# Cross-attention and a product-key expert layer: six of 32 heads summed by GpSimd, keys folded in column groups, new orders

**Profile.** How to read it: one execution, slowest core, us unless ns; L and a number is a source line. 1 busy time by engine, 2 the same in 40 slices (tenths; PEclk the granted TensorE clock), 3 DMA queues, 4 the chain that set the end, 5 groups by cost and what they waited for, 6 DMA issues and landing times.

```text
span 102.7 us, 1939 instructions; the slowest of 8 cores (100.6 to 102.7 us)
## 1 busy us (share of the span) xinstructions
PE 94.4 (92%) x593; PEld 67.0 (65%) x593; DVE 76.8 (75%) x296; ACT 69.4 (68%) x98; POOL 48.0 (47%) x103
## 2 busy tenths in 40 slices
PE   5819999999999999889989999989999999999991
PEld 2116569899685976535434997739845677688990
DVE  1326499394789689989799999789599995892751
ACT  3105133725376689999998999999997479968000
POOL 1282400002269786889959859916991000026000
PEclk9995899999996699999999999999999999999999
DMA  1989990000000000000000000000000000000000
GB/s 58 227 213 305 293 330 30 6 0 0 0 0 3 6 0 3 0 3 0 0 0 3 6 0 0 26 0 0 0 0 6 0 0 9 20 0 6 0 26 26
DMA packets 2426, 4.13 MB, mean 40 GB/s; under 512 B 240, under 2 KB 1776, under 8 KB 2288
## 3 DMA queue, kind: packets, MB, share of 16 engines
q1 hardware_dynamic: 2128, 3.67, 12.5%
q10 hardware_dynamic: 288, 0.33, 1.1%
HBM read 3.74 MB, written 0.26 MB: 39 GB/s over the span
## 4 chain that ended last, share of the span: by engine, by line
PE 62%; ACT 16%; DVE 9%; DMA 5%; issue 4%; SPq 1%; DVEq 0%; ACTq 0%
PE psum L435 9%; PE psum L425 9%; ACT below L607 6%; PE psum L443 6%; PE psum L470 5%; DMA ctxT<-in_ctxT 5%; PE psum L415 5%; PE psum L370 5%; DVE scores L837 5%; PE psum L356 3%; PE psum L399 3%; PE psum L314 3%; PE psum L286 3%; PE psum L346 3%; ACT simsT L596 3%
## 5 line engine op out<-in xcount | busy, mean ns | idle before, releaser
L607 ACT ACTIVATE below<-psum,best 128x1024 bf16<-128x1024 f32 x32 | 34.7, 1135 | 3.0 <-PE psum L425 3.0
L837 DVE SCALAR_TENSOR_TENSOR scores<-psum,scores 128x1024 f32<-128x1024 f32 x17 | 20.6, 1221 | 5.5 <-PE psum L435 5.0
L425 PE MATMUL psum<-spread,simsT 128*128 128x512 f32 x64 | 23.4, 458 | 0.3 <-DVE scores L837 0.3
L435 PE MATMUL psum<-below,below_ident 128*128 128x512 bf16 x64 | 19.1, 383 | 1.0 <-ACT below L607 1.0
L711 POOL TENSOR_TENSOR probsT<-probsT,wqT 128x1024 f32<-128x1024 f32 x4 | 9.5, 2372 | 17.4 <-ACT probsT L614 17.4
L425 PEld LDWEIGHTS psum<-spread,simsT 128*128 128x128 f32 x64 | 10.9, 190 | 4.7 <-DVE scores L837 1.5
L657 POOL TENSOR_SCALAR var_eps<-mean_var 128x1 f32<-128x1 f32 x8 | 1.5, 190 | 21.0 <-DVE mean_var L733 20.6
L435 PEld LDWEIGHTS psum<-below,below_ident 128*128 128x128 bf16 x64 | 4.5, 98 | 8.3 <-ACT below L607 5.7
L566 ACT ACTIVATE probsT<-psum 128x512 f32<-128x512 f32 x8 | 4.8, 598 | 7.4 <-PE psum L356 7.3
L775 DVE TENSOR_REDUCE peak<-psum 128x8 f32<-128x512 f32 x8 | 5.4, 684 | 5.5 <-PE psum L346 5.5
L470 PEld LDWEIGHTS psum<-up,geluT 128*128 128x128 f32 x64 | 7.9, 192 | 0.9 <-DVE geluT L848 0.4
(11 more groups left out here) (85 smaller groups left out, 179.3 us busy)
## 6 DMA issues: line engine op xcount, KB each, us to landing
wqT<-in_wqT SPq DMA_DIRECT2D x1, 1024.0 KB, 9.0
spread_f<-in_spread SPq DMA_DIRECT2D x1, 512.0 KB, 10.3
downT<-in_downT SPq DMA_DIRECT2D x1, 512.0 KB, 10.1
up<-in_up SPq DMA_DIRECT2D x1, 512.0 KB, 10.6
x_in<-in_x SPq DMA_DIRECT2D x2, 128.0 KB, 4.4
keysT<-in_keysT SPq DMA_DIRECT2D x1, 256.0 KB, 6.2
out<-y_out SPq DMA_DIRECT2D x4, 64.0 KB, 1.5
for_out<-in_for_out ACTq DMA_DIRECT2D x1, 192.0 KB, 4.1
```

Source lines behind the costliest of these rows:

```text
L425: mm = pe.matmul(ps[:, s * BANK:(s + 1) * BANK], simsT[:, t, h, :], spread[:, s * BANK:(s + 1) * BANK], start=True, stop=False, skip_group ...
L435: mm = pe.matmul(bank(b + s), below_ident[:], below[:, b // 2, s * BANK:(s + 1) * BANK], start=False, stop=True, skip_group_check=True)
L607: nc.scalar.activation(below[:, p.bank // 2, :], p.ps[:], ACT.Relu, scale=-1.0, bias=best[:, t, h, TOP - 1:TOP]).then_inc(below_ready[p.ba ...
L837: ins = nc.vector.scalar_tensor_tensor(total, p.ps[:], 0.0, total, ALU.max, ALU.add)
```

**Timings so far.**

| | before |
|---|---|
| time, median of 3 | 104.82 us (104.0 to 104.93) |
| profiled execution, span of its slowest core | 102.7 us (cores 100.6 to 102.7) |
| busy: TensorE, VectorE, ScalarE, GpSimd | 94.4, 76.8, 69.4, 48.0 us |
| share of the chain of waits | TensorE 62%, ScalarE 16%, VectorE 9%, DMA 5% |

**Reference program.**

```python
x = x + attention(layernorm(x), ctx)        # 16 heads of 8, 64 context rows
n = layernorm(x); x_norm = n * rsqrt(mean(n * n) + EPS) * norm_w
q = (x_norm @ wq).reshape(B, T, 8, 2, 128)
sim = einsum('bthpd,hkpd->pbthk', q, keys)  # 8 heads, 2 sides, 32 keys
s1, i1 = top_k(sim[0], 16); s2, i2 = top_k(sim[1], 16)
all_scores = s1[..., :, None] + s2[..., None, :]
final_scores, pk = top_k(all_scores, 16)    # the 16 best of the pairs
hidden = gelu(einsum('btd,bthkd->bthk', x_norm, wd)) * relu(final_scores)
out = x + einsum('bthk,bthkd->btd', hidden, wu)   # wd, wu: rows of 1024 experts
```

**Change tried.** Six pairs of tile and head, (0,7), (1,7), (2,6), (2,7), (3,6) and (3,7), no longer go through TensorE and ScalarE. GpSimd forms all their 1024 sums from the similarities (`outer`), VectorE sets those below the 16th best to zero in place (`mask`), and GpSimd waits meanwhile (`resume`). The first such head of a tile is the start of VectorE's total; a second one (tiles 2 and 3) is turned by TensorE as a third source of the gather. VectorE then adds 16 heads, and ScalarE copies out 10. The keys are folded into the query weights by matmuls that write 32 rows each, and the result is turned by four transposes. The zero matmuls ahead of products are gone (the 7 of the warm-up stay). The context comes in one transfer with the weights for keys and values, at the head of ScalarE's queue. The rounding of the spread matrix moves from ScalarE to GpSimd, a part of the normalisation from GpSimd to VectorE, and the best 8 sums of a head are found in a list of 45 pairs ahead of the 87 candidates. The orders on all engines, the bank table and the split of heads are new.

```diff
-ACT_HEADS = ((1, 4, 6), (1, 4, 6), (1, 4, 6), (1, 4))
-
-DVE_HEADS = tuple(tuple(h for h in range(RH) if h not in a) for a in ACT_HEADS)
-
-DVE_LAST = (3, 5, 2, 0)
-
-OUT_ORDER = (0, 2, 1, 3)
-
+
+PAIRED = [7, 7, 6, 6]
+OUTER = [[7], [7], [6, 7], [6, 7]]
+ALONE = [[4], [4], [4], [4]]
+MORE = [[5, 6], [5, 6], [5], [5]]
+SUMMED = [[1, 0, 2, 3], [2, 1, 0, 3], [0, 2, 3, 1], [3, 0, 2, 1]]
+GATHERS = [2, 2, 3, 3]
...
-    ('attnT', 3): 2, ('kv', 0): 1, ('kv', 1): 3, ('norm', 2): 2, ('pairs', 0, 2): 1, ('pairs', 1, 6): 1,
-    ('pairs', 1, 7): 1, ('pairs', 2, 6): 1, ('probs', 0, 0): 1, ('q', 0): 1, ('q', 1): 1, ('scores', 0, 0): 1,
-    ('sims', 2): 1, ('simsT', 1, 0): 4, ('simsT', 1, 1): 1,
...
-            def make_sim_w(part):
-
+            def fold_keys(part):
 
                 if part == 0:
-                    claim("sim_w")
+                    claim("fold")
                     pe.wait_ge(routing_loaded, 32)
-                for h in (2 * part, 2 * part + 1):
-                    for s in range(2):
-                        at = (2 * h + s) * NK
-                        mm = pe.matmul(bank(PLACES["sim_w",])[:, at:at + NK], wqT[:, 2 * h + s, :], keysT[:, h, s, :],
-                                       start=True, stop=True)
-                if 2 * part + 2 == RH:
-                    give(mm, "sim_w")
+                ps = bank(PLACES["fold",])
+                for n in (2 * part, 2 * part + 1):
+                    for k in range(GROUP):
+                        h, s = (GROUP * n + k) // 2, (GROUP * n + k) % 2
+                        mm = pe.matmul(ps[k * NK:(k + 1) * NK, n * D:(n + 1) * D], keysT[:, h, s, :],
+                                       wqT[:, 2 * h + s, :], start=True, stop=True)
+                if part == 1:
+                    give(mm, "fold")
+
+            def turn_fold():
+                ps = claim("sim_w")
+                was_read("fold")
+                for n in range(HALF_CHUNKS):
+                    mm = pe.transpose(ps[:, n * P:(n + 1) * P], folded[:, n * D:(n + 1) * D], ident)
+                give(mm, "sim_w")
...
             def project_kv(b):
                 ps = claim("kv", b)
                 pe.wait_ge(for_kv_loaded, 16)
-                pe.wait_ge(ctx_loaded, 16)
-                pe.matmul(ps[:, 0:CTX], wkT, ctxT[:, b, 0:CTX], start=True, stop=True)
-                give(pe.matmul(ps[:, CTX:CTX + D], ctxT[:, b, :], wvT, start=True, stop=True), "kv", b)
+                pe.matmul(ps[:, 0:CTX], wkT, ctxT[:, b, :], start=True, stop=True)
+                for half in range(2):
+                    mm = pe.matmul(ps[half * CTX:(half + 1) * CTX, CTX:CTX + D], ctxT[:, b, :], wvT, start=True,
+                                   stop=True)
+                give(mm, "kv", b)
...
+            gathered = {}
+
+            def gather(t, s, h):
+
+                n = gathered[t, s] = gathered.get((t, s), 0) + 1
+                if n == 1:
+                    claim("kept", t, s)
+                if h == TOTAL:
+                    was_read("lowered", t, SUMMED[t][-1])
+                    src = kept_dve(t)
+                else:
+                    src = homes[t, h]
+                    if h in OUTER[t]:
+                        pe.wait_ge(masked[t, h], 1)
+                    elif h == ALONE[t][0] and MORE[t]:
+                        pe.wait_ge(kept_summed[t], len(MORE[t]))
+                    else:
+                        was_read("lowered", t, h)
+                last = n == GATHERS[t]
                 for c in range(HALF_CHUNKS):
                     e = s * BANK + c * P
                     mm = pe.matmul(bank(PLACES["kept", t, s])[:, c * P:(c + 1) * P], src[:, e:e + P], ident,
-                                   is_transpose=True, start=(first and c == 0), stop=last, skip_group_check=True)
-                return mm
-
-            def gather_act(t, s):
-
-                claim("kept", t, s)
-                if len(ACT_HEADS[t]) > 1:
-                    pe.wait_ge(kept_summed[t], len(ACT_HEADS[t]) - 1)
-                else:
-                    was_read("lowered", t, ACT_HEADS[t][0])
-                turn_kept(t, s, kept_act(t, 0), True, False)
-
-            def gather_dve(t, s):
-
-                if not ACT_HEADS[t]:
-                    claim("kept", t, s)
-                was_read("lowered", t, DVE_LAST[t])
-                give(turn_kept(t, s, kept_dve(t), not ACT_HEADS[t], True), "kept", t, s)
+                                   is_transpose=True, start=(n == 1 and c == 0), stop=last, skip_group_check=True)
+                if last:
+                    give(mm, "kept", t, s)
...
             sp.dma_start(x_in[:, 0:BATCH_TILES, :], x_v[0]).then_inc(x_loaded[0], 16)
-            sp.dma_start(for_kv[:], for_kv_in).then_inc(for_kv_loaded, 16)
-            sp.dma_start(ctxT[:], ctxT_in).then_inc(ctx_loaded, 16)
-            for b in range(1, BATCHES):
-                tiles = slice(b * BATCH_TILES, (b + 1) * BATCH_TILES)
-                sp.dma_start(x_in[:, tiles, :], x_v[b]).then_inc(x_loaded[b], 16)
+            sp.dma_start(for_q[:], for_q_in).then_inc(for_q_loaded, 16)
             sp.dma_start(keysT[:], keysT_in).then_inc(routing_loaded, 16)
...
-                act.dma_start(for_q[:], for_q_in).then_inc(for_q_loaded, 16)
+                act.dma_start(for_kv[:], for_kv_in).then_inc(for_kv_loaded, 16)
+                act.dma_start(x_in[:, BATCH_TILES:, :], x_v[1]).then_inc(x_loaded[1], 16)
...
-            def round_spread():
-                act.wait_ge(spread_loaded, 16)
-                nc.scalar.activation(spread[:], spread_f[:], ACT.Identity).then_inc(spread_ready, 1)
+            def copy_fold():
+                p = product(act, "fold")
+                nc.scalar.activation(folded[:], p.ps[:], ACT.Identity).then_inc(p.done, 1)
...
+            def root_in(b):
+                tiles = slice(b * BATCH_TILES, (b + 1) * BATCH_TILES)
+                pool.wait_ge(var_ready[b], 1)
+                nc.gpsimd.tensor_tensor(rstd[:, 0, tiles], var_eps[:, 0, tiles], neg_half[:],
+                                        ALU.pow).then_inc(rstd_ready[b], 1)
+
+            def root_attended(t):
+                pool.wait_ge(var2_ready[t], 1)
+                nc.gpsimd.tensor_tensor(rstd[:, 1, t:t + 1], var_eps[:, 1, t:t + 1], neg_half[:, 0:1],
+                                        ALU.pow).then_inc(rstd2_ready[t], 1)
+
+            def round_spread():
+                pool.wait_ge(spread_loaded, 16)
+                nc.gpsimd.tensor_copy(spread[:], spread_f[:]).then_inc(spread_ready, 1)
...
+            def pair_few(t, q):
+
+                hs = slice(RH // 2 * q, RH // 2 * (q + 1))
+                pool.wait_ge(lists_sorted[q][t], 1)
+                add_rects(few[:, t, hs, :], FEW, t, hs).then_inc(few_ready[q][t], 1)
...
+            def outer(t, h):
+
+                pool.wait_ge(sims_ready[t], 1)
+                shape = [P, NK, NK]
+                nc.gpsimd.tensor_tensor(homes[t, h].rearrange("p (i j) -> p i j", i=NK),
+                                        sims[:, t, h, 0, :].unsqueeze(2).to_broadcast(shape),
+                                        sims[:, t, h, 1, :].unsqueeze(1).to_broadcast(shape),
+                                        ALU.add).then_inc(outer_ready[t, h], 1)
+
+            def resume(t, h):
+
+                pool.wait_ge(masked[t, h], 1)
...
+            def find_first(t, q):
+
+                dve.wait_ge(few_ready[q][t], 1)
+                for h in range(RH // 2 * q, RH // 2 * (q + 1)):
+                    reached[t, h] = step(nc.vector.max(best[:, t, h, :], few[:, t, h, :]))
...
+            def add_rects(dst, rects, t, hs):
+                at = 0
+                n = RH // 2
+                for i0, ni, j0, nj in rects:
+                    a = sorted8[:, t, hs, 0, i0:i0 + ni].unsqueeze(3).to_broadcast([P, n, ni, nj])
+                    b = sorted8[:, t, hs, 1, j0:j0 + nj].unsqueeze(2).to_broadcast([P, n, ni, nj])
+                    ins = nc.gpsimd.tensor_tensor(dst[:, :, at:at + ni * nj].rearrange("p h (i j) -> p h i j", i=ni),
+                                                  a, b, ALU.add)
+                    at += ni * nj
+                return ins
...
+            def find_rest(t, q):
 
                 heads = range(RH // 2 * q, RH // 2 * (q + 1))
+                hs = slice(heads.start, heads.stop)
                 dve.wait_ge(cands_ready[q][t], 1)
                 for h in heads:
-                    reached[t, h] = step(nc.vector.max(best[:, t, h, 0:MAX8], cands[:, t, h, :]))
-                for h in heads:
                     dve.wait_ge(dve_step, reached[t, h])
-                    reached[t, h] = step(nc.vector.match_replace(cands_rest[:, h, :], best[:, t, h, 0:MAX8],
+                    reached[t, h] = step(nc.vector.match_replace(cands_rest[:, h, :], best[:, t, h, :],
                                                                  cands[:, t, h, :], 0.0))
                 for h in heads:
```

(150 more changed lines are left out.)

263 lines of the change are left out of this document (119 added, 144 removed), and 3 rows, old and new, of the table PLACES.

**Predicted.** The prediction took TensorE to bound the kernel nearly all the way, with VectorE the next limit. It took 5.7 + 1 us off TensorE's path, less about 0.7 lost to VectorE: 104.8 - 6 = 98.8 us, range 95.5 to 102.5 us.

**Effect.** The edit cost 8.8% of the run time.

| | before | after |
|---|---|---|
| time, median of 4 | 104.88 us | 113.66 us (112.96 to 113.86) |
| ratio to before | | 1.088, 95% interval 1.081 to 1.094 |
| span of the profiled core | 102.7 us | 112.1 us |
| busy: TensorE, VectorE, ScalarE, GpSimd | 94.4, 76.8, 69.4, 48.0 | 92.1, 87.3, 62.4, 55.4 us |
| chain of waits | TensorE 62%, VectorE 9% | TensorE 43%, VectorE 34% |

The forecast was 98.8 us.

The account below looks back on a forecast made before the run.

Parts of the forecast that it names:

- additions against masks: On VectorE: five fewer additions of 1.22 us against six masks estimated at 1.2 us, about 1 us more.
- The start is worth about 1 us: At the start TensorE waits for the context; bringing it first on another queue was worth about 1 us.
- Taking away the zeros is worth 1.6 us: On TensorE: 15 zero matmuls outside the warm-up at 0.22 us, 3.3 us in all, half taken as gain.
- TensorE and ScalarE are spared some 6 and 8 us: TensorE: six heads' pair and lowering go, about 5.9 us; ScalarE: six maskings, a copy and a rounding, some 8 us.
- GpSimd's idle time takes the six heads: On GpSimd: six outer sums of 2.37 us, 14 us on 48 busy, fit into its idle 55 us.
- The forecast's strongest rival: GpSimd's chain gets late, cuts wait for it, VectorE ends last at about 106.5 us; slower by over 1% given 0.06.

**Why the prediction was wrong.**

**The direction was wrong, and the main cause is one operation that the forecast did not see.** It said 98.8 us; 113.66 us came. The change gives VectorE eight `tensor_scalar` operations that add a margin to the 16th best sums of four heads, SBUF to SBUF, 128x4 elements. They took 1141 ns in the mean, 9.1 us in all, and up to 2.4 us where GpSimd was busy, since such an operation was held until one of GpSimd's ended; with GpSimd idle one took 0.23 us. With this margin added by operations of one element, 0.2 us each, the kernel went from 1.088 to 1.022 of the time before (1.012 by its two shortest executions). A like operation put into the kernel before, with ScalarE waiting for four heads at once, cost 3.6%. The forecast put this term at nothing. The forecast had counted VectorE's work as additions against masks, about 1 us more; its busy time rose by 10.5 us, from 76.8 to 87.3. The masks were sized well: 1.28 us measured, 1.2 estimated.

**"The start is worth about 1 us" was wrong in sign.** It looked only at the transfer of the context, which did come sooner. The same reordering made `for_out` (weights of the output projection) the third transfer of its queue, where it landed after 9.1 instead of 4.1 us, and held TensorE 2.2 us by way of GpSimd and VectorE. With the second half of x put back on the other queue, and the margin added by operations of one element, the ratio was 1.005, against 1.022 with the latter alone (1.012 by two executions): 0.7 to 1.7 points. Swapping only the two transfers in the change as it was made it 1.097, as x then took the bad place.

**"Taking away the zeros is worth 1.6 us" was wrong in sign and the worst sized.** The zero matmuls in the chain of waits looked like work in TensorE's way; there were 22 outside the warm-up, of 0.42 us in the mean, not 15 of 0.22 us as the forecast counted. The kernel before without them takes 1.105 of its time: TensorE ran at half speed until about 41 us. In the change with margin and transfer mended TensorE's granted clock was 0.53 from 7 to 18 us; nine zeros put there made it 1.00 and brought the kernel from 105.2 to about 102.45 us (two executions of four).

**"TensorE and ScalarE are spared some 6 and 8 us" held as work, not as time.** With margin, transfer and zeros at the start mended, TensorE's busy time was 86.8 us against 94.4, and ScalarE's 62.0 against 69.4. The two products that the six heads no longer need fell from 42.5 to 35.2 us busy; that each head was worth 0.99 us of the kernel's time, as forecast, no run shows.

**"GpSimd's idle time takes the six heads" held, and the masks alone cost little, as said.** The outer sums took 1.91 us, not the 2.37 estimated. In the kernel with margin and transfer mended, leaving out sums, masks, waits and gathers altogether gained 0.7 points.

**The forecast's strongest rival, that GpSimd's waits for masks make the cuts late, was partly right, and was given 0.06.** Without these waits the change as it was went from 1.088 to 1.053, though three masks then took 2.00 to 2.67 us instead of 1.28. These 3.5 points and those of the held operations overlap: with the latter mended, waits, sums and masks together are worth 0.7.

**What adds up.** Between forecast (0.943 of before) and result (1.088) lie 14.5 points. The held operations and the transfer make 8.3 together (6.5 and 1.7 by the ratios, 7.5 and 0.7 by two executions), and the zeros at the start about 2.5, by two executions. Of the last 3.7, 1.5 are the gain that the forecast booked for striking the zeros: without that term it says 100.4 us, and about 102.45 us were measured. The rest stays open. The other 13 zeros, of the middle stages, were never put back into the change, and that is one possible cause. Another is the order of the work. TensorE's matmuls that spread pairs, in ten-microsecond windows (busy us and count, then granted clock), of the kernel before and of the one with margin and transfer mended:

```profile
30.00:40.00 10.00, 2.24 (x6) 0.83 0.01 3
40.00:50.00 10.00, 4.17 (x11) 1.00 0.00 1
```

```profile
30.00:40.00 10.00, 0.70 (x2) 1.00 0.01 3
40.00:50.00 10.00, 2.36 (x8) 1.00 0.01 2
```

By 50 us 17 of these products were out before and 10 after, while VectorE was 9.4 and 9.7 us busy of 10 from 40 to 60 us, much of it with sorting and finding lists. VectorE's share of the chain of waits was 45% there, against 9% before. That the new orders bring the list work of several tiles ahead of the first heads is read from the traces alone; no run changed the orders.

**What to carry to other kernels.**

Ahead of a `tensor_scalar` from SBUF to SBUF on VectorE, even one of four elements, look at what GpSimd has in hand: its price was at least that operation's rest, up to 2.4 us here for four elements, and an operation on one element did not pay it. Dummy matmuls that stand in the chain of waits are not a cost to strike out before a run without them. When a transfer is moved to the front, look at what takes the last place of its queue.

**What the runs showed that was not expected.**

A kernel whose TensorE was busy 95 to 100% of the time ran at half speed for 30 us: the same four transposes took 1.08 us at 13.5 us and 0.63 us at 42 us. The granted clock in the records showed it on three of the eight cores only. The windows of the kernel before without its zeros, on a core that shows it and on one that does not (columns: busy us and operations of TensorE, weight loads, VectorE, ScalarE, GpSimd; then granted clock, DMA share, GB/s):

```profile
20.00:30.00 10.00, 10.00 (x52) 9.31 (x52) 3.02 (x8) 2.84 (x6) 0.01 (x1) 0.50 0.01 2
```

```profile
20.00:30.00 10.00, 10.00 (x52) 9.31 (x52) 2.45 (x6) 2.84 (x6) 0.00 (x0) 1.00 0.01 2
```

Both did 52 matmuls in these 10 us, at the same pace, and four transposes took 1.06 to 1.09 us on both; one record says 0.50, the other 1.00. So a granted clock below 1.00 was borne out by the lengths here, while a 1.00 need not be true: the pace of TensorE is better read from the length of one and the same product. The Trainium skill, "TensorE: Matmul & The Clock Gate", section "Part 1: The HAM clock gate", warns that the recorded events can be unreliable; this trace agrees, with 0.50 and 1.00 for one pace. The same section says that the array runs at full or at half rate by how busy it has been. The two rates are seen here, but by the profile's busy time TensorE was busy 9.5 to 10 us of every 10 and still stayed at the lower one for 30 us, so that column did not tell which rate would be granted.
